# First attention on one core: where TensorE's sums of exponentials stand among the score pairs

## The chip, the cores and the metric
The kernel runs on one core of a Trainium2 chip. The metric is the time of the whole program on the device, in microseconds; lower is better.

## The reference, cut to what matters
Two layers work on an image of 256 channels and 64 by 64 positions, which are 4096 tokens. The change lies in the attention of the first layer (eight heads of 32 channels); q and k are scaled to unit length.

```
qkv = einsum('oc,bcs->bos', w_qkv, xf)              # xf: 256 x 4096
q, k, v = split into 8 heads, each 4096 x 32
q, k = l2norm(q), l2norm(k)
attn = softmax(einsum('bhsd,bhtd->bhst', q, k) * temperature)
out = einsum('bhst,bhtd->bhsd', attn, v)
x = x + einsum('oc,bchw->bohw', w_proj, out)
```

Behind it come a layer norm, a second attention over the 32 largest scores of each row, and a mixture of eight experts. None of these is touched by the change.

## The kernel before
The program is a series of blocks, one behind the other: `group_norm_and_qkv`, `attention_0` (the change is here), `project_and_norm`, `qkv_1`, `attention_1`, and the experts. Within a block each engine runs a list of instructions written out by hand, and semaphores order the engines against each other. No scheduler moves anything.

**Runs, tiles, groups, pairs.** `attention_0` makes 16 runs (`RUNS`), one for each head and half of the queries (2048 of them). A run has four tiles of 512 queries (`TILES`), and a tile has eight groups (`GROUPS`) of 512 keys. So a run has 32 groups (`NG`) and 64 score pairs (`NU`), two pairs to a group. The first run, then a loop of three turns with four runs each, then the last three runs written out: that is `runs` (the helper is shared by the engines).

**What a group needs.** For each of its two pairs, `scores` (line 587) makes two matmuls, 128 keys by 512 queries each, into one of three PSUM slots (`RING_S`, `place`). ScalarE takes the exponential of the pair (line 489, 128x1024) into `probs`, a ring of four groups in SBUF. Then `weighted` (line 600) multiplies the four quarters of the group with the values, 32 columns wide, into the accumulator `PS_O`: four matmuls in f32, at four column positions of the array, which the trace shows as eight records. The sum of the exponentials, the denominator, is made by VectorE for six groups of a tile (lines 542, 544, 546: add the two pairs, then add to `acc`), and for groups 1 and 5 of each tile (`PE_SUMS`, `by_pe`) by TensorE: `summed` (line 612) multiplies the same quarters with a matrix of ones into `PS_D`, again four matmuls of the same shape as those of `weighted`.

**The order on TensorE.** In group g of a run, the first pair of g is issued, then `weighted` for group g - 2 (`LAG` = 2), then the second pair of g. Where group g - 2 is one of TensorE's sums, which is at g = 3 and g = 7 of each tile, `summed` for g - 2 stands behind the second pair. In the program's counting within a tile, call the pairs S0 to S15, the products V0 to V7 (by the group whose values they weigh) and the two sums Sum1 and Sum5. S14, V5, S15, Sum5 then end a tile's turn, and S0 and V6 of the next one follow.

**Waits.** A score pair waits on `exp_done` until the exponential three pairs back has freed its PSUM slot. `weighted` waits for the exponentials of its group. Group 0 of a tile (V0) also waits on `o_copied`: ScalarE must have copied the accumulator of the tile before out (`copy_out`, line 477), which it does behind the exponential of S2, and only once V7 of the old tile is done. Sum1 waits on `den_done`: VectorE must have taken the sums of the tile before out of `PS_D` (`add_pe_sums`, line 510). ScalarE's exponentials wait for their score pair (`s_ready`), and for the ring of `probs`: products done (`pv_done`, which for groups 1 and 5 the sum raises), and VectorE's sums done (`sum_done`).

**The fold.** Once per run, in group 6 of its first tile, TensorE folds the numerators and denominators of the run before (line 624: four and four matmuls 32 columns wide, 16 records), with a PSUM slot of its own in the ring (`FOLD_PLACE`); VectorE transposes and divides, and GpSimd copies the result into the image.

```
scores(n, hb, half, 2 * g)
...
    weighted(m, mb, w)
scores(n, hb, half, 2 * g + 1)
if by_pe(w) and (g >= LAG or not first_run):
    summed(m, w)
```

Of the kernel before, what the change touches and what calls it, by code (L numbers as in the profile page):

```python
# [324 lines left out]
def attention_0(nc, ctx, ps, big, cst, negt, qk_scr, x_slots, out):  # L325
# [15 lines left out]
    LAG = 2  # L341
# [23 lines left out]
    def by_pe(g):  # L365

        return g % GROUPS in PE_SUMS
# [11 lines left out]
    def place(u):  # L379
        return u if u < FOLD_PLACE else u + 1  # L380

    def holder_before(p):

        p -= RING_S
        while p == -1:
            p -= RING_S
        if p == FOLD_PLACE:
            return "fold"
        if p < 0:
            return p + PLACES - 1 - NU  # L390
        return p if p < FOLD_PLACE else p - 1

    def runs(eng, body):


        body(0, 0, 0, 0)
        with eng.Fori(0, RUNS // 4 - 1) as i:
            for k in (1, 2, 3, 4):
                body(i * 4 + k, i + k // 4, k // 2 % 2, k % 2)
        for n in range(RUNS - 3, RUNS):  # L400
            body(n, n // 4, n // 2 % 2, n % 2)
# [12 lines left out]
    with nc.Block() as block:  # L414
        @block.sync
        def _(sp):
            def load(hb, rows):
                for a in range(2):
                    for part in range(2):
                        at = 64 * a + 32 * part  # L420
                        sp.dma_start(qst[hb][at:at + D, :], qk_scr[0, part, rows, :]).then_inc(heads_loaded[hb], 16)
                        sp.dma_start(kst[hb][at:at + D, :], qk_scr[1, a, rows, :]).then_inc(heads_loaded[hb], 16)

            for hb in range(2):
                load(hb, bass.ds(hb * D, D))
            sp.wait_ge(blank_ready, 2)
            for f in range(FILLS):
                sp.dma_start(x_slots.rearrange("(r p) c -> p r c", p=P)[:, FILL * f:FILL * f + FILL, :], blank).then_inc(filled, 16)
            sp.dma_start(out[S:S + SLOT, :].rearrange("(t p) c -> p t c", p=P), blank[:, 0:SQ, 0:C]).then_inc(filled, 16)
            sp.wait_ge(filled, 16 * FILLS + 16)  # L430
            with sp.Fori(0, HEADS // 2 - 1) as hp:
                for hb in range(2):

                    sp.wait_ge(fold_done, hp * 4 + (1 + 2 * (hb + 1)))
                    load(hb, bass.ds(hp * 2 * D + (hb + 2) * D, D))
# [127 lines left out]
        @block.tensor  # L563
        def _(pe):

            pe.sem_inc(fold_done, 1)
            pe.sem_inc(image_done, 1)
            pe.sem_inc(turn_done, 1)
            pe.sem_inc(o_copied, 1)
            pe.sem_inc(den_done, 1)  # L570
            pe.sem_inc(pv_done, RING_P)
            pe.wait_ge(ones_ready, 1)

            def ring_free(n, p):

                v = holder_before(p)
                if v == "fold":
                    pe.wait_ge(turn_done, n * 2 + 1)
                else:
                    pe.wait_ge(exp_done, n * NU + (RING_S + v + 1))  # L580

            def scores(n, hb, half, u):
                ring_free(n, place(u))
                at = 2 * (place(u) % RING_S)
                for a in range(2):
                    k = 2 * (u % (2 * GROUPS)) + a
                    last = nc.tensor.matmul(ps[:, at + a, :], kst[hb][:, P * k:P * k + P],  # L587
                                            qst[hb][:, 2048 * half + 512 * (u // (2 * GROUPS)):][:, 0:512],
                                            start=True, stop=True)
                last.then_inc(s_ready, 1)  # L590

            def weighted(n, hb, g):

                t, r = g // GROUPS, g % GROUPS
                pe.wait_ge(exp_done, n * NU + (RING_S + 2 * g + 2))
                if r == 0:

                    pe.wait_ge(o_copied, n * TILES + (t + 1))
                for j in range(4):
                    last = nc.tensor.matmul(ps[32 * j:32 * j + 32, PS_O, :], vh[hb][:, 4 * r + j, :],  # L600
                                            probs[:, g % RING_P, j, :], start=(r == 0), stop=(r == GROUPS - 1),
                                            tile_position=(0, 32 * j))
                if not by_pe(g):
                    last.then_inc(pv_done, 1)

            def summed(n, g):

                t, r = g // GROUPS, g % GROUPS
                if r == PE_SUMS[0]:
                    pe.wait_ge(den_done, n * TILES + (t + 1))  # L610
                for j in range(4):
                    last = nc.tensor.matmul(ps[32 * j:32 * j + 32, PS_D, :], ones, probs[:, g % RING_P, j, :],
                                            start=(r == PE_SUMS[0]), stop=(r == PE_SUMS[-1]), tile_position=(0, 32 * j))
                last.then_inc(pv_done, 1)

            def fold(n):


                pe.wait_ge(o_copied, n * TILES + (TILES + 1))
                pe.wait_ge(den_done, n * TILES + (TILES + 1))  # L620
                at = 2 * (FOLD_PLACE % RING_S)
                for bank, w, a in ((at, cst[:, C_FOLD:C_FOLD + D], outT), (at + 1, ones, den)):
                    for t in range(TILES):
                        last = nc.tensor.matmul(ps[32 * t:32 * t + 32, bank, :], w, a[:, 512 * t:512 * t + 512],
                                                start=True, stop=True, tile_position=(0, 32 * t))
                last.then_inc(fold_done, 1)

            def run(n, hp, hb, half):
                first_run = isinstance(n, int) and n == 0
                pe.wait_ge(heads_loaded[hb], hp * 128 + 128)  # L630
                pe.wait_ge(vh_ready, hp * 4 + 2 * (hb + 1))
                for g in range(NG):
                    if g == FOLD_AT and not first_run:
                        ring_free(n, FOLD_PLACE)
                        fold(n - 1)
                    scores(n, hb, half, 2 * g)
                    if g >= LAG:
                        m, mb, w = n, hb, g - LAG
                    else:
                        m, mb, w = n - 1, hb if half else 1 - hb, NG + g - LAG  # L640
                    if g >= LAG or not first_run:
                        weighted(m, mb, w)
                    scores(n, hb, half, 2 * g + 1)
                    if by_pe(w) and (g >= LAG or not first_run):
                        summed(m, w)

            runs(pe, run)
            for g in range(NG - LAG, NG):
                weighted(RUNS - 1, 1, g)
                if by_pe(g):  # L650
                    summed(RUNS - 1, g)
            fold(RUNS - 1)
# [1213 lines left out]
```

## Time and profile before
| | |
|---|---|
| median of 3 runs | 3013.11 us (3012.16 to 3013.41) |
| the profiled execution | 3016.03 us |
| its span, first to last instruction | 3014.2 us |
| TensorE busy (matmuls) | 2808.8 us, 93% |
| VectorE busy | 2332.6 us, 77% |
| ScalarE busy | 2157.9 us, 72% |
| exponentials of the first attention, line 489 | 1024, from 178.3 to 1381.8 us |
| copies of the accumulator, line 477 | 64 |

The profile is one execution, taken by the hardware profiler. Busy time is the union of an engine's instruction times. TensorE's matmuls are pipelined, and the trace models their ends, so that blocks overlap by some hundredths of a microsecond: what a block of matmuls costs is read from its start to the start of the next. PEld is TensorE's weight load, PE its matmul, DVE VectorE, ACT ScalarE, POOL GpSimd. In a row of the timeline, instructions of one kind that follow each other are merged (x8), and the bracket tells how long the engine was idle before them and which instruction released it.

### The profile page before, as it was taken

The numbers are of one execution on the slowest core, as the hardware profiler recorded it, in microseconds if no ns is written. First come the engines' busy times: TensorE is split into PE (matmuls) and PEld (weight loads), VectorE is DVE, ScalarE is ACT, GpSimd is POOL, SyncE is SP. The second block draws the span as 40 slices with busy tenths as digits, with TensorE's granted clock in tenths as the row PEclk, the third lists the DMA queues.
The fourth block names the chain that finished last, engine by engine and source line by source line (L and its number), as shares of the span: only waits on it lengthen the run. The fifth ranks groups of instructions, "written<-read, shape, count | busy, mean of one in ns | idle before, by whom it ended". The sixth has DMA issues, their size and how long they took to land. (4 is left out here: it accounts for less than half of the span.)

```text
span 3014.2 us, 58694 instructions
## 1 busy us (share of the span) xinstructions
PE 2808.8 (93%) x18114; PEld 1687.4 (56%) x18114; DVE 2332.6 (77%) x4825; ACT 2157.9 (72%) x3183; POOL 942.5 (31%) x875
## 2 busy tenths in 40 slices
PE   5889999999999999997879999999999976999998
PEld 2422222222222222223459889889889875999998
DVE  7848888788878888886576777777777755999997
ACT  1269999899989999994017777777777764777775
POOL 1300000000000000000004445445445454999997
PEclk9989999999999999999889999999999987999999
DMA  2289101010101010001400000000000015777775
GB/s 106 77 241 300 29 1 29 2 29 1 29 2 29 1 29 1 1 1 60 126 9 14 26 22 25 25 22 25 26 22 24 27 46 156 226 225 225 227 221 129
DMA packets 169303, 212.16 MB, mean 70 GB/s; under 512 B 15872, under 2 KB 153472, under 8 KB 167040
## 3 DMA queue, kind: packets, MB, share of 16 engines
q1 hardware_dynamic: 154560, 190.32, 20.8%
q0 software_dynamic: 14528, 19.40, 3.2%
q8 instruction: 83, 1.36, 0.2%
q14 instruction: 132, 1.08, 0.1%
HBM read 133.49 MB, written 76.19 MB: 70 GB/s over the span
## 5 line engine op out<-in xcount | busy, mean ns | idle before, releaser
L489 ACT ACTIVATE big<-ps,big 128x1024 f32<-128x1024 f32 x1024 | 1068.4, 1126 | 113.1 <-PE ps L587 113.1
L587 PE MATMUL ps<-big 128*128 128x512 f16 x2048 | 557.9, 384 | 17.1 <-DMA big<-qk_scr 13.0
L600 PE MATMUL ps<-big 128*32 128x512 f32 x4096 | 545.9, 605 | 20.3 <-ACT big L477 20.3
L544 DVE TENSOR_TENSOR big<-big 128x1024 f32<-128x1024 f32 x320 | 393.1, 1228 | 192.9 <-ACT big L489 172.1
L587 PEld LDWEIGHTS ps<-big 128*128 128x128 f16 x2048 | 146.7, 97 | 654.9 <-ACT big L489 427.4
L1028 POOL TENSOR_TENSOR w_parts<-extra,w_parts 128x512 fp32r<-128x512 f32 x256 | 328.7, 1289 | 442.1 <-ACT w_parts L1218 439.2
L546 DVE TENSOR_TENSOR big<-big 128x1024 f32<-128x1024 f32 x320 | 397.0, 1241 | 11.0
L453 POOL COPY big<-big 128x512 f32 (+1 forms) x16 | 9.8, 613 | 1203.9 <-DVE big L527 1203.9
L1620 POOL TENSOR_TENSOR e_parts<-big,e_parts 128x512 fp32r<-128x512 f32 x228 | 306.8, 1827 | 29.6 <-ACT e_parts L1713 29.6
L1083 PE MATMUL ps<-v_hi,w_parts 128*128 128x256 f32 x1024 | 305.9, 299 | 0.0
L1202 ACT ACTIVATE big<-ps 128x512 f32<-128x512 f32 x256 | 149.6, 596 | 215.0 <-PE ps L1085 180.0
L1085 PE MATMUL ps<-v_hi,w_parts 128*128 128x256 f32 x1024 | 290.3, 284 | 0.0
L1084 PE MATMUL ps<-v_lo,w_parts 128*128 128x256 f32 x1024 | 290.3, 283 | 0.0
L1306 DVE MAX8 extra<-big 128x8 f32<-128x128 f32 x1024 | 216.6, 279 | 77.0 <-ACT big L1202 73.7
L1217 ACT ACTIVATE extra<-ps 128x512 f32<-128x512 f32 x256 | 153.9, 601 | 105.6 <-PE ps L1121 99.4
L1719 ACT ACTIVATE ps<-ps,big 128x256 f32<-128x256 f32 x312 | 142.8, 458 | 118.6 <-PE ps L1653 116.8
L1083 PE MATMUL ps<-k_hi,q_parts 128*128 128x512 f32 x512 | 216.1, 422 | 10.6 <-POOL q_parts L1022 10.6
L600 PEld LDWEIGHTS ps<-big 128*32 128x32 f32 x4096 | 81.2, 108 | 242.1 <-ACT big L489 134.8
L1353 DVE SCALAR_TENSOR_TENSOR big<-big,extra 128x1024 f32<-128x1024 f32 x128 | 175.5, 1422 | 46.6 <-issue 46.6
L1085 PE MATMUL ps<-k_hi,q_parts 128*128 128x512 f32 x512 | 202.4, 395 | 0.0
L1084 PE MATMUL ps<-k_lo,q_parts 128*128 128x512 f32 x512 | 202.2, 395 | 0.0
L1084 PEld LDWEIGHTS ps<-v_lo,w_parts 128*128 128x128 f32 x1024 | 196.5, 192 | 2.5
(202 smaller groups left out, 5900.1 us busy)
## 6 DMA issues: line engine op xcount, KB each, us to landing
big<-w_in SPq DMA_DIRECT2D x78, 1024.0 KB, 7.2
x_slots<-big SPq DMA_DIRECT2D x34, 1040.0 KB, 12.8
big<-qk_scr SPq DMA_DIRECT2D x64, 256.0 KB, 6.5
big<-x_slots SPq DMA_DIRECT2D x39, 260.0 KB, 2.7
qk_scr<-big SPq DMA_DIRECT2D x64, 128.0 KB, 1.9
big<-b_in SPq DMA_DIRECT2D x39, 128.0 KB, 8.1
big<-x_in SPq DMA_DIRECT2D x8, 512.0 KB, 7.9
big<-xT_in SPq DMA_DIRECT2D x4, 1024.0 KB, 10.1
```

The costliest lines, as they stand in the source:

```text
L489: nc.scalar.activation(probs[:, g % RING_P, 2 * (u % 2):2 * (u % 2) + 2, :], ps[:, at:at + 2, :], ACT.Exp, bias=bound[hb]).then_inc(exp_do ...
L544: nc.vector.tensor_tensor(out=tmp[g % 2], in0=a, in1=b, op=ALU.add).then_inc(sum_done, 1)
L546: ch.link(nc.vector.tensor_tensor(out=acc, in0=acc, in1=tmp[g % 2], op=ALU.add))
L587: last = nc.tensor.matmul(ps[:, at + a, :], kst[hb][:, P * k:P * k + P], qst[hb][:, 2048 * half + 512 * (u // (2 * GROUPS)):][:, 0:512], s ...
L600: last = nc.tensor.matmul(ps[32 * j:32 * j + 32, PS_O, :], vh[hb][:, 4 * r + j, :], probs[:, g % RING_P, j, :], start=(r == 0), stop=(r == ...
L1028: nc.gpsimd.tensor_tensor(out=w_lo[c % RING_W], in0=wT[c % 2], in1=w_hi[c % RING_W].bitcast(F32), op=ALU.subtract).then_inc(lo_ready, 1)
L1083: nc.tensor.matmul(out, left_hi, right_hi, start=start, stop=False)
L1084: nc.tensor.matmul(out, left_hi, right_lo, start=False, stop=False)
L1085: return nc.tensor.matmul(out, left_lo, right_hi, start=False, stop=stop)
L1306: ins = nc.vector.max(pieces[:, 8 * g:8 * g + 8], score[:, PIECE * g:PIECE * g + PIECE])
L1353: nc.vector.scalar_tensor_tensor(out=work[b][:, cols], in0=score[:, cols], scalar=top[b][:, TOPK - 1:TOPK], in1=work[b][:, cols], op0=ALU. ...
L1620: nc.gpsimd.tensor_tensor(out=lo, in0=raw, in1=hi.bitcast(F32), op=ALU.subtract).then_inc(w_split, 1)
```

## The change
`summed` moves ahead of the second score pair. In the groups g = 3 and g = 7 of each tile the order on TensorE was: first pair, `weighted`, second pair, `summed`; it is now: first pair, `weighted`, `summed`, second pair. The first pair of the next group then follows the second one directly. No matmul, transfer or wait is added or taken away, and the other engines' lists are the same.

```diff
--- before.py
+++ after.py
@@ -640,9 +640,9 @@
                         m, mb, w = n - 1, hb if half else 1 - hb, NG + g - LAG
                     if g >= LAG or not first_run:
                         weighted(m, mb, w)
+                        if by_pe(w):
+                            summed(m, w)
                     scores(n, hb, half, 2 * g + 1)
-                    if by_pe(w) and (g >= LAG or not first_run):
-                        summed(m, w)
 
             runs(pe, run)
             for g in range(NG - LAG, NG):
```

The first piece is TensorE's list in the first run, at group 3 of its first tile (`exp_done` is raised by ScalarE's exponentials, `den_done` by VectorE's line 510). Rows with - are of before, rows with + of the change.

```order
 L600 MATMUL ps<-big 32x512 [waits exp_done]
 L600 MATMUL ps<-big 32x512 x3
-L587 MATMUL ps<-big 128x512 [waits exp_done]
-L587 MATMUL ps<-big 128x512
 L612 MATMUL ps<-big 32x512 [waits den_done]
 L612 MATMUL ps<-big 32x512 x3
 L587 MATMUL ps<-big 128x512 [waits exp_done]
 L587 MATMUL ps<-big 128x512
+L587 MATMUL ps<-big 128x512 [waits exp_done]
+L587 MATMUL ps<-big 128x512
```

The second pair (line 587, with its wait for a free PSUM slot) went from the place between `weighted` (600) and `summed` (612) to the place behind `summed`, and the next group's first pair stands right behind it. Sum1's wait on `den_done` now stands ahead of both.

The second place is the end of a tile, group 7 of the first run's second tile, and the start of the next one, again on TensorE. Before:

```order
L600 MATMUL ps<-big 32x512 x4
L587 MATMUL ps<-big 128x512 x2
L612 MATMUL ps<-big 32x512 x4
L587 MATMUL ps<-big 128x512 x2
L600 MATMUL ps<-big 32x512 x4
L587 MATMUL ps<-big 128x512 x4
L600 MATMUL ps<-big 32x512 x4
```

With the change:

```order
L600 MATMUL ps<-big 32x512 x4
L612 MATMUL ps<-big 32x512 x4
L587 MATMUL ps<-big 128x512 x4
L600 MATMUL ps<-big 32x512 x4
L587 MATMUL ps<-big 128x512 x4
L600 MATMUL ps<-big 32x512 x4
```

Lines 600 and 612 adjoin, eight matmuls of one shape in a row, and the two score pairs that stood alone (x2 and x2) are one block (x4). The list has one block less for each of TensorE's sums.

## Rows read from the trace of the kernel before

**Rows 1.** The page, busy time and share of the span by engine
```profile
PE 2808.8 (93%) x18114; PEld 1687.4 (56%) x18114; DVE 2332.6 (77%) x4825; ACT 2157.9 (72%) x3183; POOL 942.5 (31%) x875
```

**Rows 2.** PE, PEld, DVE, ACT, POOL busy (x), PEclk, DMA, GB/s; 300 to 1150
```profile
300.00:1150.00 850.00, 833.56 (x5233) 178.81 (x5228) 697.26 (x632) 769.46 (x767) 19.33 (x23) 1.00 0.07 16
```

**Rows 3.** Waits, 300 to 1150: total us, times, longest us
```profile
ACT big L489 <- PE ps L587: 80.7, 204, 1.9
...
PEld ps L600 <- ACT big L477: 35.7, 45, 0.8
```

**Rows 4.** TensorE's timeline: start us, us, instructions [idle before]; 512.6 to 525
```profile
512.63 1.06 PE L600 MATMUL ps<-big 128*32 128x512 f32 x8
513.63 0.61 PE L587 MATMUL ps<-big 128*128 128x512 f16 x2
514.16 1.06 PE L612 MATMUL ps<-big 128*32 128x512 f32 x8
515.16 0.60 PE L587 MATMUL ps<-big 128*128 128x512 f16 x2
515.70 1.07 PE L600 MATMUL ps<-big 128*32 128x512 f32 x8
516.70 1.04 PE L587 MATMUL ps<-big 128*128 128x512 f16 x4
517.66 1.07 PE L600 MATMUL ps<-big 128*32 128x512 f32 x8
518.66 1.04 PE L587 MATMUL ps<-big 128*128 128x512 f16 x4
520.00 1.07 PE L600 MATMUL ps<-big 128*32 128x512 f32 x8 [0.30 <-ACT big L477]
...
521.96 1.07 PE L600 MATMUL ps<-big 128*32 128x512 f32 x8
...
523.50 1.07 PE L612 MATMUL ps<-big 128*32 128x512 f32 x8
```

**Rows 5.** Timeline of TensorE, the fold in the sixth run, 566 to 568.9
```profile
566.56 1.06 PE L624 MATMUL ps<-big,cst 128*32 128x512 f32 x8
567.44 1.04 PE L624 MATMUL ps<-big 128*32 128x512 f32 x8
568.42 0.61 PE L587 MATMUL ps<-big 128*128 128x512 f16 x2
```

**Rows 6.** Timeline, the last groups of the stage, 1381.3 to 1384
```profile
1381.56 1.07 PE L612 MATMUL ps<-big 128*32 128x512 f32 x8
1382.01 0.13 PEld L600 LDWEIGHTS ps<-big 128*32 128x32 f32 x4 [0.30 <-ACT big L489]
...
1382.44 1.90 PE L600 MATMUL ps<-big 128*32 128x512 f32 x16
```

**Rows 7.** Timeline of ScalarE, 511.38 to 520
```profile
511.38 4.14 ACT L489 ACTIVATE big<-ps,big 128x1024 f32<-128x1024 f32 x4
515.80 1.11 ACT L489 ACTIVATE big<-ps,big 128x1024 f32<-128x1024 f32 x1 [0.29 <-PE ps L587]
517.34 2.12 ACT L489 ACTIVATE big<-ps,big 128x1024 f32<-128x1024 f32 x2 [0.42 <-PE ps L587]
519.35 0.60 ACT L477 ACTIVATE big<-ps 128x512 f32<-128x512 f32 x1
```

**Rows 8.** Timeline of VectorE, 512.5 to 526
```profile
516.15 1.23 DVE L544 TENSOR_TENSOR big<-big 128x1024 f32<-128x1024 f32 x1
...
520.62 0.68 DVE L510 SCALAR_TENSOR_TENSOR big<-ps,big 128x512 f32<-128x512 f32 x1
```

**Rows 9.** Line 612: count, min/median/max ns, first to last start
```profile
L612 PE MATMUL ps<-big x1024: 592/605/617, 185.6 to 1382.0; 128*32 128x512 f32 x171
```

**Rows 10.** TensorE's timeline, a turn of the loop over runs, 550 to 554
```profile
550.76 1.07 PE L612 MATMUL ps<-big 128*32 128x512 f32 x8
553.20 0.60 PE L587 MATMUL ps<-big 128*128 128x512 f16 x2 [1.37 <-issue]
```

## The prediction
> **What bounds the kernel now.** I read the page first: TensorE is busy 93% of the span [rows 1]. The change touches only the first attention, so next I took a stretch of that stage. From 300 to 1150 us TensorE is busy 833.56 of 850 us, at a granted clock of 1.00, its level of 2.4 GHz; ScalarE 769.46 and VectorE 697.26 [rows 2]. TensorE's missing 16.4 us have two owners: 45 waits for ScalarE's copy, 0.30 us of idle matmul time each [rows 3, 4], which is 13.5, and two turns of the loop over runs with 1.37 or a little more each [rows 10]. So TensorE sets the pace, and where it waits, it waits for the copy. ScalarE in turn is short of work at times: 80.7 us in 204 waits for score pairs [rows 3]. Its share of 91% is no sign of a second bound, since records of neighbouring exponentials overlap: four in a row take 4.14 us with the last one lasting about 1.11, so one starts every (4.14 - 1.11) / 3 = 1.01 us [rows 7].
>
> The timeline of TensorE gives the price of each block, from its start to the next start [rows 4]. `weighted` takes 513.63 - 512.63 = 1.00. A lone score pair takes 0.53 (513.63 to 514.16) or 0.54. A sum takes 515.16 - 514.16 = 1.00. Two pairs in one block take 517.66 - 516.70 = 0.96, not 1.07. Each change between the two kinds of matmul costs something that lies outside the matmuls. A tile has two halves, one with each of TensorE's sums: V5 to V1 of the next tile is 521.96 - 512.63 = 9.33, and V1 to V5 is the same row of blocks without the wait for the copy, which makes the block ahead of V0 520.00 - 518.66 = 1.34 long and not 0.96 to 0.97: so 8.96, and 18.29 for a tile.
>
> **What the change removes.** It removes one change of kind there and back for each sum. The number of sums is 1024 records / 8 = 128 [rows 9], two to each of 64 tiles.
>
> Score side: two lone pairs (0.53 + 0.54) become one block (0.96 to 0.97). Saves 0.10.
>
> Product side: V and Sum adjoin. The nearest row is the fold, eight and eight records of the same 128x32 shape, with other weights and another PSUM bank in the second eight: 568.42 - 566.56 = 1.86, where two separate blocks take 2.00 [rows 5]. Saves 0.14. The end of the stage has the pair itself in reverse order, a sum and then a product: 1382.44 - 1381.56 = 0.88 for the first [rows 6], which saves 0.12. I take the fold, because it has the change back to score pairs behind it, as here. The lower bound of the product side is no saving at all, the upper one 0.14.
>
> Why could it be none? In the rows, the weights of the next product are loaded at 1382.01, while the sum's matmuls, from 1381.56 to 1382.6, are still running [rows 6]. The Trainium skill says otherwise, in "TensorE: Matmul & The Clock Gate", Part 3, The mechanism: a weight load overlaps running matmuls only if it goes to other row groups; products and sums here all use the whole height of the array, so by that rule 1.86 would be 2.00. This trace speaks against it, and the rival below prices it.
>
> A half without the copy is thus shorter by 0.10 + 0.14 = 0.24, if TensorE stays the bound. 64 of these: 15.4 us.
>
> **The half with the copy.** V0 cannot start before the copy is done, and ScalarE sets when that is. Let me walk it from V5 at 512.63 [rows 4, 7]. Before: the exponential of S0 starts 0.64 after its pair does (515.16 to 515.80), the one of S1 at 517.34, again 0.64 behind its pair, then S2, and the copy at 519.35; V0 starts 0.65 behind that, at 520.00. Now S15 starts at 512.63 + 1.86 = 514.49, its exponential at 515.13. Before, S15 ran from 513.63, so ScalarE runs dry here, for 0.6 us. From then on its work is there in time: S0 follows S15 at once, and S1 starts at 514.49 + 0.97 + 1.00 = 516.46, its result is there at 517.10, and ScalarE comes to it at 515.13 + 2 x 1.01 = 517.15. The copy is the fourth step behind the exponential of S15, at 515.13 + 4 x 1.005 = 519.15. V0 starts at 519.80, not at 520.00. So this half gains 0.20; the other 0.04 goes into a longer wait for the copy, which V0 could have passed at 519.40. Its bounds are 0 and 0.24.
>
> There are 64 copies. The last is behind the end of the work, and two fall behind a turn of the loop: there TensorE is idle for 1.37 us with "issue" as the releaser [rows 10], and I take it that S0 starts when the turn is made, whatever stood ahead of it. I cost these three halves at nothing: 61 x 0.20 = 12.2 us. At the end the last exponential comes later, and the last product with it, by under 0.5 us.
>
> **What is queued behind the moved work.** The second pair comes 0.86 later. The tightest waits in the walk: S4 starts at 518.86 and needs its slot back from the exponential of S1, which ends at 517.15 + 1.11 = 518.26, 0.6 us before. No product waits: V0 is at 519.80, and the exponentials of its group ended at 518.26. Sum1 now has two pairs behind it, and it waits for VectorE's line 510. That line runs at 520.62 for 0.68, 4.47 behind the add of group 7 at 516.15 [rows 8]. The add needs the exponential of S15, now done at 515.13 + 1.11 = 516.24, so line 510 comes some 0.15 later and ends at 521.45. Sum1 comes at V1 (521.76) + 0.86 = 522.62; before it was 523.50 [rows 4]. The cover shrinks from 2.2 to 1.2 us and holds. DMA issues and the other engines' lists do not move; what follows the stage moves up as a whole.
>
> **The sum.** 15.4 + 12.2 = 27.6 us. Against the profiled execution 3016.0 - 27.6 = 2988.4. The profiled one was 2.9 us above the median of the runs, so against the median 3013.1 - 27.6 = **2985.5 us**, 0.9% less. Of a tile, 18.29 become 17.85.
>
> **Rivals.**
> 1. *The copy takes its half back.* If the exponential of S15 starts 0.2 later than walked (longer to hear of the pair, or steps of 1.06 and not 1.01), the copy stands at 519.35 as before and only the other half gains: 3013.1 - 15.4 = 2997.7. For it: the copy binds in every tile. Against it: the intervals of 0.64, 0.65 and 1.01 are steady in the rows.
> 2. *Adjoining products and sums saves nothing.* Then a half gains 0.10; S15 starts at 514.63, the copy at 519.29, and its half gains 0.06: 64 x 0.10 + 61 x 0.06 = 10.1, so 3003.0. That is the rule quoted from the Trainium skill. Against it: rows 5 and 6.
> 3. *ScalarE becomes the bound and nothing is gained*: about 3013. ScalarE needs 16 x 1.01 + 0.60 = 16.8 us for a tile that takes 17.85, so it would have to lose 1.1 us to waits that the walk does not have. The instruction lists show that the move itself happens.
> 4. *Slower: Sum1 waits for line 510.* The wait now stands ahead of S7 and S8, so all that VectorE is late holds up scores, exponentials and products. It decides from 1.2 us (the cover) + 0.44 (the gain of a tile) = 1.6 us more delay than I walked. Two further instructions of 1.23 ahead of line 510 [rows 8] would be 2.46 - 1.2 = 1.26 late, 64 x (1.26 - 0.44) = 52 us: 3065. Against it: VectorE has the time, 697 of 850 us.
>
> **How the numbers follow.** Forecast 0.72, rival 1 0.12, rival 2 0.07, rival 3 0.04, rival 4 0.05. If both halves gain 0.25 in full, 127 x 0.25 = 31.8 gives 2981.4, the lower end, rounded to 2981. The upper end takes rival 1 in: 2998. Rivals 2 to 4, 0.16 together, are left out. A measurement of this kernel can tell about 0.2%, 6 us, from no change. The forecast and rivals 1 and 2 are all faster by more than that: 0.91. Rival 3 is the same, 0.04, and rival 4 slower, 0.05.
>
> **What would show it.** In the changed profile, TensorE's line 612 should start 0.86 behind the product ahead of it, and the score block behind it should be x4 with 0.97. The next product should stand 2.83 behind the product ahead of the sum, where it was 3.07. V5 to V1 should be 9.13 (9.33 before), V1 to V5 8.72 (8.96). ScalarE should wait once per sum, by 0.6 us, and not twice; copy to V0 stays 0.65, and V0's idle time grows from 0.30 to 0.34. If line 612 starts 1.00 behind its product, rival 2 is true; if V5 to V1 stays 9.33, rival 1; if a wait of TensorE on line 510 appears, rival 4. A tile that stays at 18.29 makes the whole prediction wrong.

## The result and the profile after
The changed kernel takes 2988.12 us (median of 4 runs, 2987.86 to 2988.92) against 3012.64 us for the kernel before in the same comparison (4 runs, 3011.87 to 3013.41): a ratio of 0.9919, with a 95% interval of 0.9902 to 0.9936. That is 24.5 us less; 27.6 were forecast, and the time lies inside the forecast range. Its profiled execution has a span of 2986.2 us.

The first attention is where it happens. From the start of V0 of the first run to the start of the last product, the stage takes 1176.7 us, where it took 1201.9: 25.1 us less. The page and the stretch from 300 to 1150 us of the changed kernel, the same views as [rows 1, 2]:

```profile
PE 2777.5 (93%) x18114; PEld 1710.5 (57%) x18114; DVE 2335.4 (78%) x4825; ACT 2143.1 (72%) x3183; POOL 942.3 (32%) x875
```

```profile
300.00:1150.00 850.00, 830.86 (x5342) 198.80 (x5334) 713.71 (x644) 775.14 (x783) 19.33 (x23) 1.00 0.07 16
```

In the same 850 us TensorE now does 5342 matmul records instead of 5233, with about as much busy time [rows 2]. The matmuls did not get faster; a product with a score pair behind it still takes 1.00. What fell away is time between unlike blocks, which the modelled ends of the trace count as busy. ScalarE and VectorE do more in the same stretch too.

The waits of that stretch, as in [rows 3]:

```profile
ACT big L489 <- PE ps L587: 72.7, 116, 1.7
...
PEld ps L600 <- ACT big L477: 37.2, 45, 0.8
```

ScalarE waits for score pairs 116 times and not 204: a little more than once for each of the some 95 sums of this stretch, and no longer twice. The wait for the copy is as frequent as before, and a little longer. TensorE's timeline of one tile, from V5 to Sum1, answers to [rows 4]:

```profile
504.09 1.07 PE L600 MATMUL ps<-big 128*32 128x512 f32 x8
504.97 1.04 PE L612 MATMUL ps<-big 128*32 128x512 f32 x8
505.94 1.04 PE L587 MATMUL ps<-big 128*128 128x512 f16 x4
506.91 1.07 PE L600 MATMUL ps<-big 128*32 128x512 f32 x8
507.91 1.04 PE L587 MATMUL ps<-big 128*128 128x512 f16 x4
508.88 1.07 PE L600 MATMUL ps<-big 128*32 128x512 f32 x8
509.88 1.04 PE L587 MATMUL ps<-big 128*128 128x512 f16 x4
511.25 1.06 PE L600 MATMUL ps<-big 128*32 128x512 f32 x8 [0.34 <-ACT big L477]
...
513.22 1.06 PE L600 MATMUL ps<-big 128*32 128x512 f32 x8
514.10 1.04 PE L612 MATMUL ps<-big 128*32 128x512 f32 x8
```

Line 612 starts 0.88 behind its product, and the two blocks together, 504.09 to 505.94, take 1.85; apart they took 2.00. The score block is one of 0.97. V6 stands 2.82 behind V5, where it was 3.07. V5 to V1 is 513.22 - 504.09 = 9.13, and it was 9.33. The idle time before V0 is 0.34, and it was 0.30. ScalarE over the same stretch, answering to [rows 7]:

```profile
501.87 4.15 ACT L489 ACTIVATE big<-ps,big 128x1024 f32<-128x1024 f32 x4
506.59 4.13 ACT L489 ACTIVATE big<-ps,big 128x1024 f32<-128x1024 f32 x4 [0.57 <-PE ps L587]
510.59 0.61 ACT L477 ACTIVATE big<-ps 128x512 f32<-128x512 f32 x1
...
515.72 2.12 ACT L489 ACTIVATE big<-ps,big 128x1024 f32<-128x1024 f32 x2 [0.50 <-PE ps L587]
```

The exponential of S15 starts 506.59 - 504.09 = 2.50 behind V5, after 0.57 of idle time; three more follow without a gap, and the copy is the fourth step, 4.00 later. V0 comes 511.25 - 510.59 = 0.66 behind the copy. VectorE's two rows, answering to [rows 8]:

```profile
507.74 1.23 DVE L544 TENSOR_TENSOR big<-big 128x1024 f32<-128x1024 f32 x1 [0.21 <-ACT big L489]
...
512.21 0.68 DVE L510 SCALAR_TENSOR_TENSOR big<-ps,big 128x512 f32<-128x512 f32 x1
```

The add of group 7 is at 507.74 and line 510 at 512.21, again 4.47 later. It ends 1.21 before Sum1 at 514.10.

### The profile page after: what moved, and what is told of

The parts are those of the page before. It is cut to its first block and busy times, and to the rows that moved or that the text cites. A ratio compares the mean times of both kernels' runs of the same rounds, so it can differ in the third digit from the quotient of the medians.

```text
span 2986.2 us, 58694 instructions
## 1 busy us (share of the span) xinstructions
PE 2777.5 (93%) x18114; PEld 1710.5 (57%) x18114; DVE 2335.4 (78%) x4825; ACT 2143.1 (72%) x3183; POOL 942.3 (32%) x875
## 3 DMA queue, kind: packets, MB, share of 16 engines
q8 instruction: 83, 1.36, 0.2%
## 5 line engine op out<-in xcount | busy, mean ns | idle before, releaser
L489 ACT ACTIVATE big<-ps,big 128x1024 f32<-128x1024 f32 x1024 | 1055.1, 1131 | 102.0 <-PE ps L587 100.2
L587 PE MATMUL ps<-big 128*128 128x512 f16 x2048 | 537.7, 383 | 18.3 <-DMA big<-qk_scr 13.0
L587 PEld LDWEIGHTS ps<-big 128*128 128x128 f16 x2048 | 156.0, 98 | 581.9 <-ACT big L489 380.8
```

The lines of the kernel that those rows point to most:

```text
L489: nc.scalar.activation(probs[:, g % RING_P, 2 * (u % 2):2 * (u % 2) + 2, :], ps[:, at:at + 2, :], ACT.Exp, bias=bound[hb]).then_inc(exp_do ...
```

## The experiments
To read them I use the two halves of a tile, from the start of one product (the first of its eight records) to that of another: V5 to V1, with the copy, and V1 to V5, without. All 512 products are in each trace, so each half of each tile can be read. The table gives the values of the loop over runs, where they repeat to 0.01 us, save where the table or the text says otherwise. In the runs written out (the first and the last three) V5 to V1 is 0.09 longer, before and after alike. The last column goes from start to start.

| kernel | V5 to V1 | V1 to V5 | V1 to V5 with a fold | the two turns of the loop | V0 to last product |
|---|---|---|---|---|---|
| before | 9.33 | 8.96 | 10.92 | 10.77, 10.97 | 1201.9 |
| the change | 9.13 | 8.72 | 10.77 | 10.95, 12.50 | 1176.7 |
| sum1_only | 9.33 | 8.72 | 10.77 | 10.75, 11.07 | 1188.7 |
| sum5_only | 9.14 | 8.96 | 10.92 | 11.10, 11.16 | 1190.1 |
| sum_before_next | 9.09, at a run's end 9.60 | 8.72 | 10.76 | 14.54, 13.16 | 1184.5 |
| copy_earlier | 9.12, some 9.20 | 8.72 | 11.18 | 11.31, 12.74 | 1181.2 |
| after_again | 9.13 | 8.72 | 10.77 | 11.02, 11.04 | 1175.7 |
| next_but_run_end | 9.09, at a run's end 9.13 | 8.72 | 10.76 | 12.33, 10.99 | 1174.3 |
| copy_by_vector | 8.97, some 9.06 and 9.90 | 8.72 | 10.77 | 10.49, 10.51 | 1174.9 |
| both | 8.84, some 8.95 and 9.78 | 8.72 | 10.68 | 12.39, 12.27 | 1171.5 |
| fold_first | 9.13 | 8.72, some 8.81 | 10.68 | 10.95, 11.08 | 1176.6 |
| before_again | 9.33 | 8.96 | 10.92 | 10.75, 11.11 | 1201.4 |

With a fold, the half behind a turn is longer in most of them (10.88 to 11.00 in the two profiles of the change). In copy_by_vector and both it is 13.1 to 13.4, which is told below.

**The two sums apart: sum1_only and sum5_only.** The change for one of the two sums of a tile, the order before for the other; here for group 1:

```diff
                         weighted(m, mb, w)
-                        if by_pe(w):
+                        if w % GROUPS == PE_SUMS[0]:
                             summed(m, w)
                     scores(n, hb, half, 2 * g + 1)
+                    if w % GROUPS == PE_SUMS[1] and (g >= LAG or not first_run):
+                        summed(m, w)
```

> The new order only for group 1 of each tile, the half without the copy. Theory: that half gains 0.24 us, less 0.09 in the 12 folds of the loop over runs, and nothing else moves: 64 x 0.24 - 1.1 = 14.3 us, so 0.9953 of before. Rival (the gain needs both sums, or comes from the half with the copy): under 5 us. In the profile V1 to V5 is 8.72 and V5 to V1 is 9.33.

Measured: 2999.43 us against 3013.00, ratio 0.9953 (0.9939 to 0.9966). V1 to V5 is 8.72 and V5 to V1 9.33, as the theory has it.

> The new order only for group 5 of each tile, the half with the copy. Theory: 0.20 us in each of 61 halves is 12.2 us, less what the turns of the loop over runs lose (0.3 to 1.5 us each): 10 to 12 us, so 0.9961 to 0.9967 of before. Rival (the copy takes its half back): 0 us. In the profile V5 to V1 is 9.13 and V1 to V5 is 8.96.

Measured: 3003.82 us against 3013.00, ratio 0.9968 (0.9956 to 0.9980). V5 to V1 is 9.14, V1 to V5 stays at 8.96. The half with the copy keeps its gain, so the rival that the copy takes it back has fallen. The two parts add up: in the stage they save 13.2 and 11.8 us, and the change 25.1.

**The same number of blocks, without the delay: sum_before_next.** `summed` stands ahead of the product of the next group, so that S15 and S0 form the block and Sum5 adjoins V6. This is the piece within a run; the last two groups of the last run are changed alike.

```diff
-                        weighted(m, mb, w)
-                        if by_pe(w):
-                            summed(m, w)
+                        if by_pe(w - 1):
+                            summed(m, w - 1)
+                        weighted(m, mb, w)
```

> The sum stands ahead of the next product instead of behind its own: as few blocks as the change has, but the score pairs are not delayed. Theory (blocks cost, and the copy half lost 0.04 us because ScalarE ran dry): V1 to V5 stays at 8.72 to 8.73, and V5 to V1 is 9.09 instead of 9.13, so 2 us less than the change, 0.9910 of before. Rival (the delay of the pair costs nothing anywhere): the same as the change, within 0.5 us. Rival (the sum must adjoin its own product, whose data it reads): as slow as before.

Measured: 2992.62 us, ratio 0.9931 (0.9918 to 0.9945). The gain of 2 us over the change that I expected is not there. The interval reaches into that of the change, but in the profiles the stage is 7.8 us longer than the change's. Yet within a run V5 to V1 is 9.09, which is what the walk gave. So the saving is that of fewer blocks, whichever product the sum adjoins, and the missing 0.04 us of the half with the copy come back when S15 is not delayed. What I had missed is the end of a run: in the loop that half is 9.60 there, and the two that hold a turn are 14.54 and 13.16, some 4 us more than the two of the change. TensorE's timeline of this kernel there, from V29 (group 29 is V5 of the last tile) over S63, S0 and Sum29 to V30:

```profile
319.77 1.06 PE L600 MATMUL ps<-big 128*32 128x512 f32 x8
320.77 0.61 PE L587 MATMUL ps<-big 128*128 128x512 f16 x2
321.71 0.60 PE L587 MATMUL ps<-big 128*128 128x512 f16 x2 [0.33 <-ACT big L489]
322.25 1.06 PE L612 MATMUL ps<-big 128*32 128x512 f32 x8
323.13 0.61 PE L600 MATMUL ps<-big 128*32 128x512 f32 x4
```

S0 starts 0.94 behind S63 and not 0.43. The ring of score slots has 66 places for 64 pairs and one fold, so that it comes out even after a run; one place at its end stays empty, and S0 of a run waits for the exponential of S62, two pairs back and not three. V29 is at 319.77; the exponential of S62 starts 0.77 behind it, as in [rows 7], and takes 1.11, to 321.65: S0 follows at 321.71. The order of the change has S0 2.3 us behind V29, where this wait is long over.

**The same, except at a run's end: next_but_run_end.** The last sum of a run stays behind its own product. The piece is shown against sum_before_next.

```diff
-                        if by_pe(w - 1):
+                        if by_pe(w - 1) and w - 1 != NG - GROUPS + PE_SUMS[1]:
                             summed(m, w - 1)
                         weighted(m, mb, w)
+                        if w == NG - GROUPS + PE_SUMS[1]:
+                            summed(m, w)
```

> As sum_before_next, but the last sum of a run stays behind its own product, so that S0 of the next run has not to wait for the exponential two places back. Theory: V5 to V1 is 9.09 within a run and 9.13 at a run's end (9.60 in sum_before_next); 48 x 0.04 = 2 us less than the change. Rival (9.60 comes from the run's start itself): 9.60 stays, and the time is that of sum_before_next.

Measured: 2987.36 us against 3014.49, ratio 0.9911 (0.9898 to 0.9925). The halves are as expected, 9.09 and 9.13, and the 9.60 is gone. The time against the change (0.9920 in the same comparison) is inside both intervals, so the 2 us show in the halves and not in the time.

**The copy one exponential earlier: copy_earlier.**

```diff
-                        if u % (2 * GROUPS) == 2 * (LAG - 1):
+                        if u % (2 * GROUPS) == 2 * (LAG - 1) - 1:
```

> The change, with ScalarE's copy of the accumulator one exponential earlier, behind that of S1. Theory: V0 no longer waits for the copy (it gains up to 0.4 us), but the exponentials of S2 and S3 come later and the slot of S6 comes free 0.36 us late, so that V5 to V1 is 9.08 instead of 9.13: 0 to 3 us less than the change. Rival (the wait for the copy is all there is): V5 to V1 is 8.73, 25 us less than the change.

Measured: 2991.19 us, ratio 0.9927 (0.9913 to 0.9940), no better than the change; in the profile the stage is 4 us longer. ScalarE's and TensorE's timelines of this kernel:

```profile
508.27 3.13 ACT L489 ACTIVATE big<-ps,big 128x1024 f32<-128x1024 f32 x3 [0.58 <-PE ps L587]
511.69 0.60 ACT L477 ACTIVATE big<-ps 128x512 f32<-128x512 f32 x1 [0.30 <-PE ps L600]
```

```profile
510.56 1.06 PE L600 MATMUL ps<-big 128*32 128x512 f32 x8
511.56 1.04 PE L587 MATMUL ps<-big 128*128 128x512 f16 x4
512.52 1.06 PE L600 MATMUL ps<-big 128*32 128x512 f32 x8
513.52 0.61 PE L587 MATMUL ps<-big 128*128 128x512 f16 x2
514.35 0.61 PE L587 MATMUL ps<-big 128*128 128x512 f16 x2 [0.22 <-ACT big L489]
```

The copy now waits 0.30 for V7 to be done, and V0 at 512.52 does not wait: its score block takes 0.96. But the block behind it comes apart. S5 is at 513.52 and S6 at 514.35, 0.83 later and not 0.43, since S6 waits for the exponential of S3. That one ends 8.53 behind V5, where it was 8.12 in the change, as the copy's wait for V7 holds up the exponentials of S2 and S3. The half gains 0.01, and the half with a fold loses 0.41 (11.18 for 10.77): there S13 and S14 come apart too, 0.93 and not 0.43, and TensorE is idle for 0.33 until VectorE's second transpose is done. The wait before V0 is thus not time that can be had for nothing: remove it, and the ring of three score slots asks for almost all of it a block later.

**A second profile: after_again and before_again.** The changed kernel and the kernel before, unaltered.

> The change once more, for a second profile. Theory (the second turn of the loop over runs was long by chance of the code fetch, 12.50 us for V5 to V1): all halves are as in the first profile (9.13 and 8.72), but the two halves with a turn differ from 10.95 and 12.50 by up to 1.5 us. Rival (the new order costs the turns this much always): 10.95 and 12.50 again. The time is 0.9919 of before within its interval.

Measured: 2988.89 us against 3014.49, ratio 0.9920 (0.9906 to 0.9933). The turns are 11.02 and 11.04, so 12.50 does not come with the order every time. That fetching code is behind it, as the expectation has it, no run shows.

> The kernel before once more, for a second profile. Theory (the turns of the loop are less good for the change than for the order before): V5 to V1 with a turn is 10.7 to 11.1 again, against 10.95 to 12.50 in three halves of four of the change; all other halves as in the first profile. Rival (turns differ by chance alone): one of them reaches 12 us. The part of the program behind the stage takes 1630.9 us in the first profile; if it is anything between 1627 and 1633 here, the difference of the two spans outside the stage is not the change's.

Measured: one run, 3014.05 us. The turns are 10.75 and 11.11, the other halves are those of the first profile. The part behind the stage, from the start of its last product, takes 1630.0 us. It took 1630.9 in the first profile, 1628.5 and 1630.5 in the two of the change, and 1627.3 to 1632.7 over all kernels, none of which touches it. So of the 28.0 us between the first two spans, what lies outside the 25.1 of the stage is not the change's. Between the second two profiles the stage differs by 25.7 us.

**VectorE takes the copy: copy_by_vector, both.** ScalarE's copy is taken out, and VectorE makes it; `add_pe_sums` (line 495 here) moves ahead of the first add of the tile, so these two kernels move two things. The copy in VectorE's list:

```diff
+                    dve.wait_ge(pv_done, n * NG + (RING_P + GROUPS * (t + 1)))
                     if t == 0:
                         dve.wait_ge(fold_done, n + 1)
+                    nc.vector.tensor_copy(outT[:, 512 * t:512 * t + 512], ps[:, PS_O, :]).then_inc(o_copied, 1)
                     nc.vector.tensor_tensor(out=den[:, 512 * t:512 * t + 512], in0=acc[:, 0:512],
```

> The change, with the copy of the accumulator made by VectorE behind its last add of the tile, and line 510 moved ahead of the first add of the next tile. Theory (the wait for the copy is what is left between the two halves, and ScalarE's place in it sets it): the copy starts 6.2 us behind V5 and V0 6.95 behind it, not 7.17, so V5 to V1 is 8.92 instead of 9.13, 61 x 0.21 = 13 us less than the change. Rival (VectorE at 15.8 of 17.7 us per tile becomes the bound): no less than the change, with waits of ScalarE or TensorE on VectorE.

Measured: 2989.39 us against 3014.49, ratio 0.9919 (0.9906 to 0.9933), as the change and not 13 us less. Most halves gained, 8.97 for 9.13, near the 8.92 that I expected, and the theory is right there. But once in every second run the half is 9.90. The rows of one:

```profile
340.72 1.04 POOL L441 COPY big<-big 128x1024 f32 x1
340.77 2.07 DVE L536 TENSOR_TENSOR big<-big 128x1024 f32<-128x1024 f32 x1
...
345.64 0.69 DVE L541 COPY big<-ps 128x512 f32<-128x512 f32 x1 [0.20 <-DVE big L536]
...
346.39 1.07 PE L587 MATMUL ps<-big 128*32 128x512 f32 x8 [1.11 <-DVE big L541]
```

While GpSimd copies the values for the next head (line 441, and line 440 ahead of it), VectorE's add takes 2.07 and not 1.23; with no copy of GpSimd beside them, these adds take 1.21 to 1.23 in the whole loop. VectorE runs late, its copy is only done after V7 has long been ready, and V0 waits 1.11. With the copy on ScalarE, such lateness of VectorE had reserve; now it is on the path. VectorE's own loop turns cost some 2.4 us more each, for another reason. Line 495 and Sum1 behind the first of them:

```profile
551.23 0.69 DVE L495 SCALAR_TENSOR_TENSOR big<-ps,big 128x512 f32<-128x512 f32 x1 [3.20 <-issue]
...
551.98 1.06 PE L599 MATMUL ps<-big 128*32 128x512 f32 x8 [1.37 <-DVE big L495]
```

VectorE is idle for 3.20 us at the turn (3.19 in the change), but the turn now begins behind its copy, which had to wait for V7. Sum1 stands 2.44 behind V1, which is at 549.54, and not 0.88: this is rival 4 of the prediction. It makes 1.6 of the 2.4 us; where the rest goes was not followed. The rival of this run (VectorE as the bound) is thus right at these places, not in every tile.

`both` puts next_but_run_end and this copy together:

> next_but_run_end with the copy by VectorE. Theory: the pair S15 is not delayed, VectorE reaches the copy at 5.9 us behind V5, when V7 is just done, and V0 does not wait: V5 to V1 is 8.73 to 8.76 within a run, 8.92 at its end; 48 x 0.38 + 13 x 0.21 = 21 us less than the change, about 0.985 of before. Rival (VectorE is the bound): the same as copy_by_vector.

Measured: 2981.05 us against 3014.49, ratio 0.9895 (0.9879 to 0.9911). By its median it is the fastest kernel of this study, 8 us below the change in one comparison, with 21 expected. The two intervals still touch, and the stage of its profile (1171.5) is 4 to 5 us below those of the change. VectorE's copy and V0 of a tile:

```profile
452.44 0.69 DVE L541 COPY big<-ps 128x512 f32<-128x512 f32 x1
...
453.18 1.07 PE L587 MATMUL ps<-big 128*32 128x512 f32 x8
```

V0 stands 0.74 behind the start of the copy, and V5 to V1 is 8.84 within a run: the copy is still what V0 waits for, by 0.1 us. The rest of the shortfall lies in the six late tiles (9.78) and in the turns of both engines.

**VectorE's part of the fold earlier: fold_first.**

```diff
-                        if g == FOLD_AT and not first_run:
-                            fold(n - 1)
...
+                                if g == FOLD_AT - 2 and not first_run:
+                                    fold(n - 1)
                                 dve.wait_ge(sum_done, n * NDV + (3 + upto[g]))
```

> The change, with VectorE's part of the fold one add earlier (ahead of the second add of group 4). Theory (the half with the fold is 10.77 and not 10.68 because VectorE transposes late and S14 waits for the slot): V1 to V5 with a fold is 10.68 in every run, and TensorE's score block before V5 takes 0.97, not 1.06. Rival (the 0.09 us belong to the loop, as the runs written out have 10.68): it stays at 10.77 in the loop.

Measured: one run, 2991.08 us, beside 3015.44 for one run of before, which can't show 1 us. The half with the fold is 10.68 in every run of the loop (one at a turn, 10.96), so the theory holds. The two transposes in this kernel:

```profile
560.29 0.72 DVE L518 STREAM_TRANSPOSE big<-ps 128x512 f32<-128x512 f32 x1 [0.84 <-PE ps L624]
560.93 0.67 DVE L520 STREAM_TRANSPOSE big<-ps 128x512 f32<-128x512 f32 x1
```

VectorE is idle until the fold of TensorE is done, and transposes at once. In exchange the next tile is late in every second run, 8.81 for 8.72: part of the time is shifted rather than won. These are the tiles in which line 510 ends 0.06 before Sum1, and not 0.35 as in the change.

## Why the prediction was right, and where it was not
**What bounds.** Right: TensorE's order of blocks sets the pace. A move on TensorE alone, with all other lists unchanged, took 25 us from the stage. Rival 3 has fallen: a regular tile is 9.13 + 8.72 = 17.85.

**Score side and product side.** Right in size: 0.24 per half (8.96 to 8.72). The fold was the right row for the product side: 1.85 measured for the two adjoining blocks, with 1.86 forecast. Only the split within it was off: line 612 stands 0.88 behind its product and not 0.86, as the prediction's own rows of the fold had it (566.56 to 567.44), and the block behind it follows after 0.97. The weights of the sum are loaded while the product ahead of it still runs, as these rows of the changed kernel show (a product with its load, the load for line 612, and its matmuls):

```profile
561.63 0.16 PEld L600 LDWEIGHTS ps<-big 128*32 128x32 f32 x8 [0.42 <-issue]
561.63 1.07 PE L600 MATMUL ps<-big 128*32 128x512 f32 x8
562.09 0.13 PEld L612 LDWEIGHTS ps<-big 128*32 128x32 f32 x4 [0.30 <-issue]
...
562.52 1.04 PE L612 MATMUL ps<-big 128*32 128x512 f32 x8
```

The load is at 562.09, 0.46 into a product that lasts 1.07. Line 612's matmuls follow at 562.52. So the rule of the Trainium skill ("TensorE: Matmul & The Clock Gate", Part 3, The mechanism), by which a load overlaps running matmuls only for other row groups, does not hold here, where only the columns differ; rival 2, which rested on it, has fallen. Behind a score pair it is otherwise: the product's own load is at 561.63, with its first matmul and not ahead of it. That the early load is what saves the 0.14 fits these rows and is not shown by them. Nor does a run separate what makes the two kinds unlike: the shape of the tile (128x128 and 128x32) or the type (f16 and f32).

**The half with the copy.** Right: 9.13 forecast, 9.13 measured, with the exponential of S15 2.50 behind V5, and sum5_only shows that gain alone. Rival 1 has fallen.

**The halves with a fold.** Here the term "64 of these: 15.4 us" missed. In the 12 runs of the loop that half went from 10.92 to 10.77, 0.15 and not 0.24: 1.1 us. VectorE's rows in the changed kernel:

```profile
558.38 1.23 DVE L546 TENSOR_TENSOR big<-big 128x1024 f32<-128x1024 f32 x1
559.73 0.72 DVE L518 STREAM_TRANSPOSE big<-ps 128x512 f32<-128x512 f32 x1
560.37 0.67 DVE L520 STREAM_TRANSPOSE big<-ps 128x512 f32<-128x512 f32 x1
```

The fold starts at 557.19 and its matmuls are done at 559.1, but VectorE is inside an add until 559.6, since it too runs later than before. In the kernel before, with the fold at 566.56 [rows 5], the second transpose was this one:

```profile
569.49 0.67 DVE L520 STREAM_TRANSPOSE big<-ps 128x512 f32<-128x512 f32 x1
```

It ended at 570.16, 3.60 behind the fold's start. In the changed kernel it ends at 561.04, 3.85 behind, and S14, next in a block, would have been due at 561.01: its block takes 1.06. I had listed the waits of S4, V0 and Sum1, and not that of S14 for the fold's slot. fold_first moved this one thing and got the 0.09 back.

**The turns of the loop.** I had costed them at nothing, "S0 starts when the turn is made". The gain of these halves is gone, as forecast, but they got longer, by 0.2 and 1.5 us in the first profiles and by 0.2 together in the second. The first turn of the changed kernel, V29 and then S0:

```profile
539.79 1.06 PE L600 MATMUL ps<-big 128*32 128x512 f32 x8
...
543.93 0.60 PE L587 MATMUL ps<-big 128*128 128x512 f16 x2 [1.68 <-ACT big L489]
```

S0 is 4.14 behind V29. It was 3.97: Sum29 stood 1.53 behind V29, and S0 553.20 - 550.76 = 2.44 behind Sum29 [rows 10]. The second turn was, in that one execution, followed by slow blocks, S0, V30, S1 with S2, and V31:

```profile
840.05 0.60 PE L587 MATMUL ps<-big 128*128 128x512 f16 x2 [2.02 <-ACT big L489]
840.59 1.46 PE L600 MATMUL ps<-big 128*32 128x512 f32 x8
841.97 1.89 PE L587 MATMUL ps<-big 128*128 128x512 f16 x4
843.79 1.41 PE L600 MATMUL ps<-big 128*32 128x512 f32 x8
```

V30 takes 1.38 to its successor and the score block 1.82, with no waits for ScalarE that would explain it. It was not there in after_again (11.04). Over six profiles with Sum29 and then S63 ahead of the turn (the change twice, sum5_only, copy_earlier, next_but_run_end, fold_first) the turns are 10.95 to 12.74, and over three with Sum29 last (before twice, sum1_only) 10.75 to 11.11. With Sum29 behind the turn (sum_before_next) they are 13.16 and 14.54. With the order of the change and the copy on VectorE they are 10.49 and 10.51 in copy_by_vector, the shortest of all, and 12.27 and 12.39 in both. That the new order makes slow turns likelier fits these numbers and is not shown by them.

**The ledger of the first profile.** V1 to V5: 14.3 us measured, 15.4 forecast (the folds). V5 to V1: 10.6 measured, 12.2 forecast (the turns took 1.7 more). The last product came 0.40 later relative to V29, inside the "under 0.5" of the text. V0 to V1 of the first run, at the stage's start, was 0.6 shorter (2.01 for 2.64); in before_again it is 2.01 as well, so this is not the change's. Together 25.1, and 24.5 by the medians. The forecast of 27.6 thus came out some 3 us too high by the folds and the turns, against which 0.6 us of luck stands in the stage.

**The cover of Sum1.** 1.2 us were forecast and 1.2 are there in most tiles, but not in all. In six tiles, one in every second run, it is 0.35: GpSimd copies for the next head in the tile ahead of them (at 341.57 for line 510 at 348.28), and VectorE's adds are slow there. In the kernel before, the same six tiles had 1.36 and not 2.2, and the one behind the first turn 0.67. Behind the first turn it is used up:

```profile
550.74 1.07 PE L600 MATMUL ps<-big 128*32 128x512 f32 x8
550.99 0.68 DVE L510 SCALAR_TENSOR_TENSOR big<-ps,big 128x512 f32<-128x512 f32 x1
551.72 0.16 PEld L612 LDWEIGHTS ps<-big 128*32 128x32 f32 x8 [0.83 <-DVE big L510]
```

V1 is at 550.74, line 510 ends at 551.67, and the weights of Sum1 wait for it: 0.98 behind V1 and not 0.88. Rival 4 thus occurred once in this profile, at a price of 0.1 us, and behind both turns in after_again. Its cover was computed from a regular tile, and the rest of the tiles had been in the trace too.

## What to carry to other kernels
When one engine sets the pace and its blocks alternate between two forms, count the changes of form, not only the instructions: here each pair of them that fell away was worth 0.24 us where nothing else bound, and 0.20 where ScalarE's copy did, with no instruction removed. Put like next to like where the waits allow it, and walk one period to see which late partner (here ScalarE's copy) takes part of it back. Then walk the irregular periods as well (the fold, a run's end, a loop's turn, a tile in which VectorE is slow): the regular ones came out to 0.01 us, and what was missed in the time lay in the others.

## What the runs showed that I had not expected
- A loop turn on TensorE costs between 1.4 and 4.9 us over the same half at other ends of a run, from one kernel and one execution to the next: 10.49 to 14.54 where 9.0 to 9.6 are regular.
- A VectorE add of 128x1024 took 2.07 us instead of 1.23 beside GpSimd's copy of 128x1024 in SBUF (1.04 us). With VectorE's later loop turns, this ate up what moving the copy to VectorE had won: six halves at 9.90 and two turns at 2.4 us more.
- In the runs written out, V0 starts 0.09 later behind the copy (0.75 and not 0.65) than in the loop. What causes it was not tried.
